# No plain down matrix in a fused scan and mixture-of-experts kernel: two more split down matrices, one more of them on VectorE

## The chip, the cores and the metric

The kernel runs as one program on the 8 cores of one Trainium2 chip (trn2). The metric is device time in microseconds (us) of the slowest core, as the median of several runs.

## What is computed

The reference is one layer in two halves. The first is a selective state-space mixer: the context is projected to 256 channels, convolved with 4 taps, passed through silu, projected to a step width and to the B and C rows, scanned over 256 positions with 16 states a channel, and gated with silu of the layer norm of x. The second half is a mixture of experts:

```
x = x + mixer(ctx, layernorm(x))
h = layernorm(x)
y = swiglu(h, shared)                       # (silu(h @ gate) * (h @ up)) @ down
for e in range(8):
    y = y + swiglu(h, expert e) * expert_w[:, e]     # expert_w: softmax, the best 2 of 8
x = x + y
```

Each gate and up matrix is 256 x 512 and each down matrix 512 x 256, all float32. The kernel computes every expert for every row and multiplies by the routing weight, which is zero for six of the eight.

## The kernel before, in words

Each core owns 128 of the 1024 rows and reads all 27 matrices (9 experts with a gate, an up and a down one; 512 KB each) for itself. An expert is one step i of the last loop; step 0 is the shared one. G5, U5 and D5 stand below for the gate, the up and the down matrix of step 5.

**Precision.** A float32 matmul is slow on TensorE, so most matrices are split: ScalarE casts the raw matrix to a high part (`split_hi`, L576, `w_hi`), and GpSimd subtracts to get the low part (`split_lo`, L733, `w_lo`). TensorE then multiplies three times in the reduced format: high by high, low by high, high by low (`project` for gate and up, L508; `down`, L551). The activations are split too: `xc_hi` and `xc_lo` once, and `hid_hi` (ScalarE, L684) and `hid_lo` (VectorE, L1005) in each step. G0 and U0 are multiplied whole (L488). D1 and D3 (`PLAIN_DOWNS`) are multiplied plain: `down_plain`, L530, four float32 matmuls from `hid_plain`, with no cast, no low part of the matrix and no `hid_lo`. Their raw matrices go to the space of `diag_b`, which is free once the drives of the scan are done.

**Who makes the low parts.** Of the 23 split matrices GpSimd makes 18 low parts, one after the other (`POOL_TURNS`). VectorE makes five (`DVE_LOWS`): in step 2 that of D2, in 3 of U5, in 4 of D4, in 5 of U7, in 7 of D6. It does so in two halves, each of them a copy of the high part to PSUM (L997) and a subtraction from it (L999).

**Order of the last loop.** TensorE multiplies in `ORDER`: in step i G(i), U(i), then turns the product of step i-1 (`turn`, L522), then D(i-2). After step 8 come `turn(8)`, D7 and D8. ScalarE does in step i the tanh (L674), one cast, the high part of the turned hid(i-1) (L684), and up to two casts more; `highs_by(i)` says how many casts there may be by the end of step i. VectorE does in step i: gated(i) (L977), hid(i) (L986), then its low part if the step has one, then `hid_lo` of step i-1 (L1005) if that one is split. TensorE's `turn(i)` waits for hid(i), and D(i) waits for its low part and for `hid_lo(i)`.

**Rings.** `w_raw`, `w_hi` and `w_lo` have 8 places each. The queue of SyncE (L312) asks for raw matrix j of the split ones when the low part of j-8 is made.

**The stage before.** The scan runs in 8 units of 4 states. ScalarE makes a unit's decays (L618), TensorE its drives (L400), VectorE scans it (L837 and L860), GpSimd multiplies by C (`parts`, L742), and TensorE adds up (`add_states`, L422). `HI_IN_UNIT` puts some of the first casts between the decays; `HI_FIRST` says that four are done before the mean of the new x is taken. All low parts of GpSimd follow the last of its parts. Ahead of the scan, `add_step(k, half)` (L356) computes the step widths of channel half k from input half `half`; ScalarE starts `b_t` (L605) once both input halves of k = 0 are in, GpSimd then makes the diagonals (L726), and VectorE makes `du_t` (L817).

Of the kernel before, what the change touches and what calls it, by code (L numbers as in the profile page):

```python
# [5 lines left out]
F32 = mybir.dt.float32  # L6
F32R = mybir.dt.float32r
BF16 = mybir.dt.bfloat16
ALU = mybir.AluOpType
# [16 lines left out]
IC = I // P  # L26
# [9 lines left out]
GATE, UP, DOWN = range(KINDS)  # L36
# [5 lines left out]
RAW = 8  # L42
SPLIT = 8
AHEAD = 6
PLAIN_DOWNS = (1, 3)
RING = 3
PARTS = 4
FIRST_MATS = 3
# [16 lines left out]
PLACE = {m: n for n, m in enumerate(ORDER)}  # L65

WHOLE = [PLACE[0, GATE], PLACE[0, UP]]
PLAIN = {PLACE[i, DOWN]: n for n, i in enumerate(PLAIN_DOWNS)}
SPLITS = [n for n in range(MATS) if n not in WHOLE and n not in PLAIN]
TURN = {n: j for j, n in enumerate(SPLITS)}  # L70
DVE_LOWS = {2: PLACE[2, DOWN], 3: PLACE[5, UP], 4: PLACE[4, DOWN], 5: PLACE[7, UP], 7: PLACE[6, DOWN]}
DVE_TURNS = [TURN[DVE_LOWS[i]] for i in sorted(DVE_LOWS)]
POOL_TURNS = [j for j in range(len(SPLITS)) if j not in DVE_TURNS]
FETCH = WHOLE + SPLITS[:RAW] + sorted(PLAIN) + SPLITS[RAW:]
# [7 lines left out]
def lows_of_hid(i):  # L82

    return sum(d not in PLAIN_DOWNS for d in range(i + 1))


HI_IN_UNIT = [0, 0, 0, 0, 0, 0, 1, 1]
HI_FIRST = 4


# [18 lines left out]
def build(nc, xz, xo, params, dt_w, weights, c_wire, out):  # L109
    with ExitStack() as stack:  # L110
        def sb(name, shape, dt=F32):
            return stack.enter_context(nc.sbuf_tensor(name, shape, dt))

        def sem(name):
            return stack.enter_context(nc.semaphore(name))
# [73 lines left out]
        def flat(buf, i):  # L189
            return buf[:, :, :].rearrange("p n t -> p (n t)")[:, i * I:(i + 1) * I]  # L190
# [3 lines left out]
        hid = [flat(state[0], i) for i in range(2)]  # L194
        w_down = [diag_b[:, :, :, :].rearrange("p b n c -> p (b n c)")[:, i * MAT:(i + 1) * MAT] for i in range(len(PLAIN_DOWNS))]
        hid_hi = [sb(f"hid_hi{i}", [P, IC, P], F32R) for i in range(2)]
        hid_lo = [sb(f"hid_lo{i}", [P, IC, P], F32R) for i in range(2)]
# [29 lines left out]
        ps_hid = bank[6:8]  # L227
# [5 lines left out]
        c_in = [sem(f"c_in{g}") for g in range(GROUPS)]  # L233
        down_in = [sem(f"down_in{i}") for i in PLAIN_DOWNS]
        w_in = [sem(f"w_in{i}") for i in range(RAW)]
# [32 lines left out]
        w_hi_done, w_lo_done, mat_used = sem("w_hi_done"), sem("w_lo_done"), sem("mat_used")  # L268
        hi_moved, dve_lo_done = sem("hi_moved"), sem("dve_lo_done")
        tanh_done, gated_done, hid_done = sem("tanh_done"), sem("gated_done"), sem("hid_done")  # L270
        hidt_done, hid_hi_done, hid_lo_done = sem("hidt_done"), sem("hid_hi_done"), sem("hid_lo_done")
# [46 lines left out]
        def _(pe):  # L318
# [33 lines left out]
            def add_step(k, half):  # L352

                cols = P + NS if k == 0 else P
                for b in range(BLOCKS):
                    mm = nc.tensor.matmul((ps_step[1] if k else ps_step_b)[:, b, :], u2[:, half, b * P:(b + 1) * P],  # L356
                                          step_map[:, half, k, 0:cols], start=False, stop=(half == KH - 1), skip_group_check=True)
                return mm
# [2 lines left out]
            pe.wait_ge(b_cols_done, 1)  # L361
            pe.wait_ge(u_done, 1)
            add_step(0, 0)
            pe.wait_ge(u_done, KH)
            add_step(0, 1).then_inc(dtp_done, 1)
            add_step(1, 0)
            add_step(1, 1).then_inc(dtp_done, 1)
            pe.wait_ge(par2_in, 16)
            for k in range(KH):
# [142 lines left out]
            def turn(i):  # L512

                pe.wait_ge(hid_done, i + 1)
                if i < 2:
                    pe.wait_ge(xc_t_done, KH)
                elif i - 2 in PLAIN_DOWNS:
                    pe.wait_ge(hid_hi_done, i - 1)
# [6 lines left out]
            def down_plain(i):  # L525

                pe.wait_ge(down_in[PLAIN_DOWNS.index(i)], 16)
                pe.wait_ge(hid_hi_done, i + 1)
# [41 lines left out]
        def _(act):  # L570
            def split_hi(j):

                act.wait_ge(w_in[j % RAW], 16 * (j // RAW + 1))
                if j >= SPLIT:
                    act.wait_ge(mat_used, SPLITS[j - SPLIT] + 1)
                nc.scalar.copy(w_hi[j % SPLIT][:, :], w_raw[j % RAW][:, :]).then_inc(w_hi_done, 1)  # L576
# [35 lines left out]
            def decays(u):  # L612
                k, g = UNITS[u]
                if u >= RING:
                    act.wait_ge(scan_done, u - RING + 1)
                for n in range(NG):
                    c = k * NS + g * NG + n
                    ins = nc.scalar.activation(decay[u % RING][:, n, 1:], ps_delta[k][:, 1:WIN], ACT.Exp, scale=a_neg[:, c:c + 1])  # L618
                    if u in (0, len(UNITS) - 1) and n == NG // 2 - 1:
                        ins.then_inc(half_decay_done, 1)  # L620
                ins.then_inc(decay_done, 1)
# [4 lines left out]
            for u, (k, g) in enumerate(UNITS):  # L626
                act.wait_ge(turned_done, k + 1)
                decays(u)
                for _ in range(HI_IN_UNIT[u]):
                    split_hi(split)  # L630
# [60 lines left out]
        def _(pool):  # L691
# [39 lines left out]
            def split_lo(j):  # L731
                pool.wait_ge(w_hi_done, j + 1)
                return nc.gpsimd.tensor_tensor(w_lo[j % SPLIT][:, :], w_raw[j % RAW][:, :],  # L733
                                               w_hi[j % SPLIT][:, :].bitcast(F32), ALU.subtract)

            def parts(u):
                k, g = UNITS[u]
                pool.wait_ge(c_in[g], 16)
                pool.wait_ge(scan_done, u + 1)
                if u >= PARTS:  # L740
                    pool.wait_ge(y_done, u - PARTS + 1)
                nc.gpsimd.tensor_tensor(part[u % PARTS][:, :, :], state[u % RING][:, :, OWN:],  # L742
                                        c_all[:, g * NG:(g + 1) * NG, :], ALU.mult).then_inc(part_done, 1)
# [9 lines left out]
            def gate_of_z():  # L753

                pool.wait_ge(z_done, KH)
                pool.wait_ge(tanh_z_done, 1)
                nc.gpsimd.tensor_tensor(gate2[:, :, :], tanh_z[:, :, :], z[:, :, :], ALU.mult).then_inc(gate2_done, 1)
# [7 lines left out]
            parts(0)  # L765
            parts(1)
            parts(2)
            parts(3)
            gate_of_z()
            parts(4)  # L770
            parts(5)
            parts(6)
            half_of_last_parts()
            for j in POOL_TURNS:
                split_lo(j).then_inc(w_lo_done, 1)

        @block.vector
        def _(dve):
# [144 lines left out]
            y, v, c = rstd[:, KH:], neg_half_v[:, KH:], nr[:, KH:]  # L923
# [50 lines left out]
            for i in range(STEPS + 1):  # L974
                if i < STEPS:
                    dve.wait_ge(tanh_done, i + 1)
                    nc.vector.scalar_tensor_tensor(out=gated[i % 2], in0=tanh_g[i % 2], scalar=1.0, in1=ps_gate[i % 2],  # L977
                                                   op0=ALU.add, op1=ALU.mult).then_inc(gated_done, 1)
                    if i == 0:
                        next(routing)  # L980
                    dve.wait_ge(gated_done, i + 1)
                    dve.wait_ge(mat_used, PLACE[i, UP] + 1)
                    if i >= 2:
                        dve.wait_ge(hidt_done, i - 1)
                    e = EXPERTS[i]
                    nc.vector.scalar_tensor_tensor(out=hid[i % 2], in0=gated[i % 2], scalar=wts[:, e:e + 1],  # L986
                                                   in1=ps_up[i % 2], op0=ALU.mult, op1=ALU.mult).then_inc(hid_done, 1)
                    if i == 0:
                        next(routing, None)
                if i in DVE_LOWS:  # L990
                    j = TURN[DVE_LOWS[i]]
                    dve.wait_ge(w_hi_done, j + 1)
                    for half in range(2):
                        cols = slice(half * I, (half + 1) * I)
                        if half:
                            dve.wait_ge(dve_lo_done, 2 * DVE_TURNS.index(j) + 1)
                        nc.vector.tensor_copy(ps_moved, w_hi[j % SPLIT][:, cols].bitcast(F32)).then_inc(hi_moved, 1)  # L997
                        dve.wait_ge(hi_moved, 2 * DVE_TURNS.index(j) + half + 1)
                        nc.vector.tensor_tensor(w_lo[j % SPLIT][:, cols], w_raw[j % RAW][:, cols], ps_moved,  # L999
                                                ALU.subtract).then_inc(dve_lo_done, 1)  # L1000
                if i >= 1 and i - 1 not in PLAIN_DOWNS:
                    dve.wait_ge(hid_hi_done, i)
                    if i >= 3:
                        dve.wait_ge(mat_used, PLACE[i - 3, DOWN] + 1)
                    nc.vector.tensor_tensor(hid_lo[(i - 1) % 2][:, :, :],  # L1005
                                            ps_hid[(i - 1) % 2].rearrange("p (c t) -> p c t", c=IC),
                                            hid_hi[(i - 1) % 2][:, :, :].bitcast(F32), ALU.subtract).then_inc(hid_lo_done, 1)

            dve.wait_ge(mat_used, MATS)

# [56 lines left out]
```

## Time and profile before

| | |
|---|---|
| median of 3 runs | 82.9 us (82.71 to 82.98) |
| the profiled execution, its own time | 82.91 us |
| its span, slowest core (core 2) | 81.1 us |
| spans of the eight cores | 80.3 to 81.1 us |
| granted TensorE clock, mean of each core | 0.996 to 1.000 |
| busy share of the span | TensorE 94%, weight loads 76%, VectorE 76%, ScalarE 74%, GpSimd 77% |

The span is counted from the first instruction to the last; 1.8 us of the time lie around it. A busy share is an average over stages with different limits. The last loop takes the second half of the span, and there the share of TensorE is full in every slice.

### The profile page before, as it was taken

How to read it: one execution, taken by the hardware profiler on the slowest of the kernel's cores; microseconds unless marked ns; L12 is line 12 of the kernel's file. 1: busy time of each engine (PE TensorE's matmuls, PEld its weight loads, DVE VectorE, ACT ScalarE, POOL GpSimd, SP SyncE). 2: the span in 40 equal slices, each digit the busy share in tenths (PEclk: the TensorE clock that was granted, in tenths of full speed). 3: DMA queues.
4: the chain of work that ended last, by engine and by line, in shares of the span. 5: the costliest groups of instructions: out<-in, count | busy, mean ns of one | idle time of the engine just before them, and what ended most of it. 6: DMA issues, size and time to landing. Idle time of an engine off the chain costs nothing.

```text
span 81.1 us, 1300 instructions; the slowest of 8 cores (80.3 to 81.1 us)
## 1 busy us (share of the span) xinstructions
PE 76.1 (94%) x415; PEld 61.4 (76%) x415; DVE 61.4 (76%) x110; ACT 60.3 (74%) x105; POOL 62.4 (77%) x54
## 2 busy tenths in 40 slices
PE   6998799998999899899999999999999999999970
PEld 2286587886888688664787988879788897989960
DVE  0009949999999999947996579996999962999420
ACT  6036789999999998989889988478775879932200
POOL 5024069989956759999999999999999999996000
PEclk9999999999999999999999999999999999999998
DMA  1799950486069999999788766664999993000001
GB/s 8 188 201 277 281 218 8 65 193 260 0 204 323 293 250 339 380 414 378 273 232 238 226 226 184 222 240 85 343 325 333 271 327 133 0 0 0 0 0 65
DMA packets 5366, 16.23 MB, mean 200 GB/s; under 512 B 600, under 2 KB 1256, under 8 KB 5360
## 3 DMA queue, kind: packets, MB, share of 16 engines
q1 hardware_dynamic: 5360, 16.16, 64.1%
q8 instruction: 3, 0.05, 0.2%
q14 instruction: 3, 0.02, 0.2%
HBM read 16.02 MB, written 0.14 MB: 199 GB/s over the span
## 4 chain that ended last, share of the span: by engine, by line
PE 56%; DVE 1%; issue 1%; DVEq 0%
PE bank L508 14%; PE drives L508 14%; PE drives L551 12%; PE bank L522 5%; PE drives L530 4%; PE drives L488 2%; PE bank L488 2%; PE drives L457 1%; PE drives L452 1%; DVE result L1011 1%; DVE bank L854 0%; PE bank L478 0%; DVE xo_sb L903 0%; PE drives L322 0%; DVE part L847 0%
## 5 line engine op out<-in xcount | busy, mean ns | idle before, releaser
L733 POOL TENSOR_TENSOR w_lo<-w_raw,w_hi 128x1024 fp32r<-128x1024 f32 x18 | 42.4, 2402 | 0.0
L576 ACT CAST w_hi<-w_raw 128x1024 fp32r<-128x1024 f32 x23 | 23.8, 1051 | 1.6 <-DMA w_raw<-weights 1.6
L400 PE MATMUL drives<-diag_b,du_t 128*128 128x256 f32 x64 | 15.3, 385 | 0.6 <-issue 0.6
L400 PEld LDWEIGHTS drives<-diag_b,du_t 128*128 128x128 f32 x64 | 11.6, 190 | 3.0 <-issue 1.3
L837 DVE TENSOR_TENSOR_SCAN state<-decay,drives 128x1024 f32<-128x1024 f32 x6 | 13.4, 2274 | 0.0
L618 ACT ACTIVATE decay<-bank,a_neg 128x255 f32<-128x255 f32 x32 | 12.3, 487 | 0.0
L742 POOL TENSOR_TENSOR part<-state,c_all 128x512 f32<-128x512 f32 x7 | 8.9, 1271 | 2.5 <-DVE state L837 1.6
L674 ACT ACTIVATE decay<-drives,half_scale 128x512 f32<-128x512 f32 x9 | 6.2, 689 | 4.6 <-PE drives L508 4.6
L977 DVE SCALAR_TENSOR_TENSOR decay<-decay,drives 128x512 f32<-128x512 f32 x9 | 6.1, 682 | 3.5 <-ACT decay L674 3.5
L726 POOL TENSOR_TENSOR diag_b<-par,b_t 128x256 f32<-128x256 f32 (+1 forms) x8 | 6.3, 825 | 3.0 <-ACT b_t L606 3.0
L997 DVE COPY drives<-w_hi 128x512 f32<-128x512 f32 x10 | 6.9, 693 | 2.0 <-ACT w_hi L576 1.8
L588 ACT ACT_TABLE_LOAD x6 | 7.7, 1283 | 0.8 <-PEq L1059 0.7
L792 DVE SCALAR_TENSOR_TENSOR conv<-drives,par,conv 128x256 f32<-128x256 f32 x6 | 2.6, 479 | 6.0 <-ACT conv L594 5.9
L999 DVE TENSOR_TENSOR w_lo<-w_raw,drives 128x512 fp32r<-128x512 f32 x10 | 6.9, 686 | 0.3
L986 DVE SCALAR_TENSOR_TENSOR state<-decay,wts,bank 128x512 f32<-128x512 f32 x9 | 6.7, 748 | 0.4
L684 ACT CAST hid_hi<-bank 128x512 fp32r<-128x512 f32 x7 | 4.1, 586 | 3.0 <-PE bank L522 3.0
L322 PE MATMUL drives<-const-bfloat16-1.0 128*128 128x512 bf16 (+1 forms) x13 | 5.0, 501 | 1.4 <-PEq L1059 0.8
L508 PE MATMUL drives<-w_hi,xc_hi 128*128 128x512 f32 x16 | 5.9, 448 | 0.0
L1005 DVE TENSOR_TENSOR hid_lo<-bank,hid_hi 128x512 fp32r<-128x512 f32 x7 | 4.8, 685 | 1.1 <-ACT hid_hi L684 1.1
L522 PE MATMUL bank<-par,state 128*128 128x128 f32 x36 | 5.4, 272 | 0.0
L522 PEld LDWEIGHTS bank<-par,state 128*128 128x128 f32 x36 | 4.5, 139 | 1.1
L508 PE MATMUL bank<-w_hi,xc_hi 128*128 128x512 f32 x16 | 5.0, 396 | 0.0
(130 smaller groups left out, 139.1 us busy)
## 6 DMA issues: line engine op xcount, KB each, us to landing
w_raw<-weights SPq DMA_DIRECT2D x23, 512.0 KB, 7.6
w_whole<-weights SPq DMA_DIRECT2D x2, 512.0 KB, 7.4
c_all<-c_wire SPq DMA_DIRECT2D x4, 256.0 KB, 5.1
diag_b<-weights SPq DMA_DIRECT2D x2, 512.0 KB, 8.6
par<-params SPq DMA_DIRECT2D x1, 262.5 KB, 3.2
xz_sb<-xz SPq DMA_DIRECT2D x1, 256.0 KB, 4.5
xo_sb<-xo SPq DMA_DIRECT2D x1, 128.0 KB, 3.9
out<-result SPq DMA_DIRECT2D x1, 128.0 KB, 1.7
```

What stands on the lines that cost most here:

```text
L400: mm = nc.tensor.matmul(to[:, :, b, :], du_t[:, k, b, :], diag_b[:, b, first:first + some, :], start=(b == 0), stop=True, skip_group_check ...
L508: mm = nc.tensor.matmul(out_bank, x[:, k, :], w[s][:, k * I:(k + 1) * I], start=(t == 0), stop=(t == len(todo) - 1))
L522: mm = nc.tensor.transpose(ps_hid[i % 2][:, c * P:(c + 1) * P], hid[i % 2][:, c * P:(c + 1) * P], ident)
L551: mm = nc.tensor.matmul(ps_out, h[i % 2][:, c, :], w[s][:, c * H:(c + 1) * H], start=(i == 0 and a == 0 and c == 0), stop=(i == STEPS - 1 ...
L576: nc.scalar.copy(w_hi[j % SPLIT][:, :], w_raw[j % RAW][:, :]).then_inc(w_hi_done, 1)
L588: act.preload_act_table_set(name)
L618: ins = nc.scalar.activation(decay[u % RING][:, n, 1:], ps_delta[k][:, 1:WIN], ACT.Exp, scale=a_neg[:, c:c + 1])
L733: return nc.gpsimd.tensor_tensor(w_lo[j % SPLIT][:, :], w_raw[j % RAW][:, :], w_hi[j % SPLIT][:, :].bitcast(F32), ALU.subtract)
L742: nc.gpsimd.tensor_tensor(part[u % PARTS][:, :, :], state[u % RING][:, :, OWN:], c_all[:, g * NG:(g + 1) * NG, :], ALU.mult).then_inc(part ...
L837: nc.vector.tensor_tensor_scan(state[u % RING][:, :, :].rearrange("p n t -> p (n t)"), decay[u % RING][:, :, :].rearrange("p n t -> p (n t ...
L997: nc.vector.tensor_copy(ps_moved, w_hi[j % SPLIT][:, cols].bitcast(F32)).then_inc(hi_moved, 1)
L999: nc.vector.tensor_tensor(w_lo[j % SPLIT][:, cols], w_raw[j % RAW][:, cols], ps_moved, ALU.subtract).then_inc(dve_lo_done, 1)
```

## The change

`PLAIN_DOWNS` becomes empty: D1 and D3 are cast, get low parts (on GpSimd), and their steps get `hid_lo`. There are then 25 split matrices. VectorE takes the low part of D5 as a sixth, in step 6, and `hid_lo` stands ahead of the low part in each step. GpSimd makes 19 low parts, the first of them between parts(2) and parts(3). The casts of the scan stage are one after unit 4 and two after unit 7, where they were one after unit 6 and one after unit 7. `add_step(1, 0)` is put ahead of `add_step(0, 1)`.

```
-PLAIN_DOWNS = (1, 3)
+PLAIN_DOWNS = ()
...
-DVE_LOWS = {2: PLACE[2, DOWN], 3: PLACE[5, UP], 4: PLACE[4, DOWN], 5: PLACE[7, UP], 7: PLACE[6, DOWN]}
+DVE_LOWS = {2: PLACE[2, DOWN], 3: PLACE[5, UP], 4: PLACE[4, DOWN], 5: PLACE[7, UP], 6: PLACE[5, DOWN], 7: PLACE[6, DOWN]}
...
-HI_IN_UNIT = [0, 0, 0, 0, 0, 0, 1, 1]
+HI_IN_UNIT = [0, 0, 0, 0, 1, 0, 0, 2]
...
             add_step(0, 0)
+            add_step(1, 0)
             pe.wait_ge(u_done, KH)
             add_step(0, 1).then_inc(dtp_done, 1)
-            add_step(1, 0)
             add_step(1, 1).then_inc(dtp_done, 1)
...
             parts(2)
+            split_lo(POOL_TURNS[0]).then_inc(w_lo_done, 1)
             parts(3)
...
-            for j in POOL_TURNS:
+            for j in POOL_TURNS[1:]:
                 split_lo(j).then_inc(w_lo_done, 1)
...
+                if i >= 1 and i - 1 not in PLAIN_DOWNS:
+                    dve.wait_ge(hid_hi_done, i)
+                    if i >= 3:
+                        dve.wait_ge(mat_used, PLACE[i - 3, DOWN] + 1)
+                    nc.vector.tensor_tensor(hid_lo[(i - 1) % 2][:, :, :],
...
                 if i in DVE_LOWS:
                     j = TURN[DVE_LOWS[i]]
...
-                if i >= 1 and i - 1 not in PLAIN_DOWNS:
```

On VectorE, step 2 and the start of step 3 stood as follows in the kernel before (`decay1` is gated, `state0` is hid; the number behind `w_hi` is the place in the ring of 8, so that `w_hi1` is the tenth cast).

```order
L977 SCALAR_TENSOR_TENSOR decay1<-decay0,drives0 128x512
L986 SCALAR_TENSOR_TENSOR state0<-decay1,wts,bank4 128x512
L997 COPY drives1<-w_hi1 128x512
L999 TENSOR_TENSOR w_lo1<-w_raw1,drives1 128x512
L997 COPY drives1<-w_hi1 128x512
L999 TENSOR_TENSOR w_lo1<-w_raw1,drives1 128x512
L977 SCALAR_TENSOR_TENSOR decay1<-decay0,drives0 128x512
```

The same stretch of VectorE in the change:

```order
L978 SCALAR_TENSOR_TENSOR decay1<-decay0,drives0 128x512
L987 SCALAR_TENSOR_TENSOR state0<-decay1,wts,bank4 128x512
L995 TENSOR_TENSOR hid_lo1<-bank7,hid_hi1 128x512
L1005 COPY drives1<-w_hi2 128x512
L1007 TENSOR_TENSOR w_lo2<-w_raw2,drives1 128x512
L1005 COPY drives1<-w_hi2 128x512
L1007 TENSOR_TENSOR w_lo2<-w_raw2,drives1 128x512
L978 SCALAR_TENSOR_TENSOR decay1<-decay0,drives0 128x512
```

The step has a `hid_lo` more, and its low part now reads the cast behind the one that it read before, since D1 has taken a place ahead of D2.

On ScalarE, step 2 reads in the change:

```order
L674 ACTIVATE decay0<-drives0,half_scale 128x512
L576 CAST w_hi0<-w_raw0 128x1024
L684 CAST hid_hi1<-bank7 128x512
L576 CAST w_hi1<-w_raw1 128x1024
L576 CAST w_hi2<-w_raw2 128x1024
```

It has the same number of casts as before in this step; `w_hi2`, which VectorE waits for, is the last of its three.

On ScalarE in the scan stage, from the decays of unit 4 to those of unit 7, the pieces of the difference are these (the first and the last row are the decays of units 4 and 7):

```order
 L618 ACTIVATE decay1<-bank7,a_neg 128x255 x4
+L576 CAST w_hi0<-w_raw0 128x1024
 L641 COPY bank4<-c_all 128x256
 L618 ACTIVATE decay2<-bank7,a_neg 128x255 x4
...
 L649 ACTIVATE tanh_z<-z 128x256
 L618 ACTIVATE decay0<-bank7,a_neg 128x255 x4
-L576 CAST w_hi0<-w_raw0 128x1024
 L618 ACTIVATE decay1<-bank7,a_neg 128x255 x4
```

The cast that stood behind the decays of unit 6 (`decay0`) now stands ahead of those of units 5 and 6.

## Rows read from the trace of the kernel before

**Rows 1.** The page, busy time and share of the span

```profile
PE 76.1 (94%) x415; PEld 61.4 (76%) x415; DVE 61.4 (76%) x110; ACT 60.3 (74%) x105; POOL 62.4 (77%) x54
```

**Rows 2.** The chain that ended last, in order of time: start, us, what

```profile
50.05 1.73 PE drives L530 x8
51.77 1.39 PE drives L508 x6
53.17 1.40 PE bank L508 x6
...
75.29 0.44 PE bank L522 x4
75.73 2.81 PE drives L551 x24
```

**Rows 3.** Timeline, steps 2 to 4 on ScalarE and VectorE: start, us, engine

```profile
45.92 2.00 ACT L576 CAST w_hi<-w_raw 128x1024 fp32r<-128x1024 f32 x2
47.01 0.70 DVE L997 COPY drives<-w_hi 128x512 f32<-128x512 f32 x1 [1.18 <-ACT w_hi L576]
...
48.24 0.69 ACT L674 ACTIVATE decay<-drives,half_scale 128x512 f32<-128x512 f32 x1 [0.32 <-PE drives L508]
...
49.80 0.68 DVE L977 SCALAR_TENSOR_TENSOR decay<-decay,drives 128x512 f32<-128x512 f32 x1
...
50.51 0.75 DVE L986 SCALAR_TENSOR_TENSOR state<-decay,wts,bank 128x512 f32<-128x512 f32 x1
...
54.55 0.68 DVE L977 SCALAR_TENSOR_TENSOR decay<-decay,drives 128x512 f32<-128x512 f32 x1
```

**Rows 4.** Timeline, gated(5), gated(6), hid(8) on VectorE and turn(8) on TensorE

```profile
59.40 0.68 DVE L977 SCALAR_TENSOR_TENSOR decay<-decay,drives 128x512 f32<-128x512 f32 x1
...
64.16 0.68 DVE L977 SCALAR_TENSOR_TENSOR decay<-decay,drives 128x512 f32<-128x512 f32 x1
...
73.93 0.75 DVE L986 SCALAR_TENSOR_TENSOR state<-decay,wts,bank 128x512 f32<-128x512 f32 x1
...
75.13 0.60 PE L522 MATMUL bank<-par,state 128*128 128x128 f32 x4
```

**Rows 5.** Timeline of ScalarE, units 5, 6 and 7 of the scan stage

```profile
22.39 1.59 ACT L618 ACTIVATE decay<-bank,a_neg 128x255 f32<-128x255 f32 x4
...
25.09 1.55 ACT L618 ACTIVATE decay<-bank,a_neg 128x255 f32<-128x255 f32 x4
...
26.52 1.06 ACT L576 CAST w_hi<-w_raw 128x1024 fp32r<-128x1024 f32 x1
27.45 1.59 ACT L618 ACTIVATE decay<-bank,a_neg 128x255 f32<-128x255 f32 x4
```

**Rows 6.** One line's instructions (L837), window 27.7 to 28.5: the scan of unit 6

```profile
L837 DVE TENSOR_TENSOR_SCAN state<-decay,drives x1: 2264/2264/2264, 27.5 to 27.5; 128x1024 f32<-128x1024 f32 x1
```

**Rows 7.** The low parts of GpSimd: duration ns min/median/max, first and last start

```profile
L733 POOL TENSOR_TENSOR w_lo<-w_raw,w_hi x18: 2340/2402/2453, 31.8 to 71.8; 128x1024 fp32r<-128x1024 f32 x18
```

**Rows 8.** SyncE's request for raw D6 and its landing; ScalarE's cast of it

```profile
L312 SPq DMA_DIRECT2D w_raw<-weights x1: 328/328/328, 57.7 to 57.7; - x1
DMA to landing us min/median/max: 9.0/9.0/9.0
...
66.78 1.05 ACT L576 CAST w_hi<-w_raw 128x1024 fp32r<-128x1024 f32 x1 [0.60 <-DMA w_raw<-weights]
...
67.73 0.68 ACT L674 ACTIVATE decay<-drives,half_scale 128x512 f32<-128x512 f32 x1
```

**Rows 9.** The same request on core 3, asked for at 57.3

```profile
DMA to landing us min/median/max: 6.5/6.5/6.5
```

**Rows 10.** Timeline ahead of the scan: step widths, `b_t` and `du_t`

```profile
9.11 2.14 PE L356 MATMUL bank<-step_map,u 128*128 128x144 f32 x16
...
10.39 0.27 ACT L605 ACTIVATE b_t<-bank,par 128x16 f32<-128x16 f32 x1
...
12.19 0.42 DVE L817 SCALAR_TENSOR_TENSOR du_t<-drives,delta_t 128x256 f32<-128x256 f32 x1
```

More of the change, by code:

```diff
@@ L989, in _ @@
                         next(routing, None)
+                if i >= 1 and i - 1 not in PLAIN_DOWNS:
[3 more added lines that the diff above has]
+                    nc.vector.tensor_tensor(hid_lo[(i - 1) % 2][:, :, :],
+                                            ps_hid[(i - 1) % 2].rearrange("p (c t) -> p c t", c=IC),
+                                            hid_hi[(i - 1) % 2][:, :, :].bitcast(F32), ALU.subtract).then_inc(hid_lo_done, 1)
                 if i in DVE_LOWS:
@@ L1000, in _ @@
                                                 ALU.subtract).then_inc(dve_lo_done, 1)
-                if i >= 1 and i - 1 not in PLAIN_DOWNS:
[L1002 to L1007, printed above, removed]
             dve.wait_ge(mat_used, MATS)
```

## The prediction

> **What bounds the kernel now.** I read the busy shares first [rows 1]: TensorE has 94%, the three others about 75% each, so TensorE is the likely bound, and each of the others has slack only on average. The chain of waits in order of time [rows 2] says where: from 34 us on it is TensorE alone, without a wait. One step of the last loop is there 1.40 (gate) + 1.40 (up) + 0.44 (turn) + 1.41 (a split down matrix, half of the 2.81 that D7 and D8 take) = 4.65 us. The plain D1 takes 1.73 in place of 1.41. Then the timeline of VectorE [rows 3, 4], because every turn(i) on TensorE waits for its hid(i). A step that has both a low part and `hid_lo` runs on VectorE from 49.80 to 54.55 and from 59.40 to 64.16 without a pause: 4.75 and 4.76 us, **more than TensorE's 4.65**. It survives now because only three such steps exist (3, 5 and 7), with lighter ones between, where VectorE catches up. At the end hid(8) is done at 73.93 + 0.75 = 74.68, and turn(8) starts at 75.13: 0.45 us of slack, no more. What matters is thus not the share but how long VectorE runs at 4.76 a step, and from when.
>
> **The change part by part.**
>
> *Plain down matrices gone.* Two times 1.73 - 1.41 = 0.32 [rows 2]: TensorE has 0.64 us less to do. The row of the plain one is 1.73 us for four matmuls, against 1.41 for twelve in the reduced format. The Trainium skill (FP8 and Floating Point Precision, TensorE Precision Notes) has true FP32 take 4 passes through the array; with one pass for the reduced read that is 16 against 12, or an estimate of 1.88 against 1.41, and 0.94 us less in place of 0.64. The measured 0.64 stands in the sum; either is lost if TensorE waits, which is the next point.
>
> *VectorE.* It gets one more low part (step 6) and two more `hid_lo` (of steps 1 and 3), and all steps from 2 to 7 now hold both. Two things add up:
> 1. The start. In step 2 VectorE waits 1.18 us for ScalarE's cast of D2 and starts at 47.01 [rows 3]; the low part takes it to 49.80, so 2.79. D2 is now the third cast of that step instead of the second, and the two casts of 45.92 end at 47.92. Its low part starts at about 47.96, 0.95 later. `hid_lo(1)`, moved ahead, lies in the gap and costs nothing. gated(3) starts at 47.96 + 2.79 = 50.75. Its tanh is done at 48.93 [rows 3], so from here nothing but VectorE's own work holds VectorE.
> 2. The pace. Steps 3 to 7 take 5 x 4.76 = 23.8 [rows 3, 4], with no light step between. gated(8) starts at 74.55, hid(8) 0.71 later (49.80 to 50.51) and is done 0.75 after that: 76.01. turn(8) can start at about 76.05, against 75.13. What follows on TensorE is unchanged (D7 and D8, 2.81), so the end moves by **+0.92**.
>
> On TensorE this shows as waits, 0.64 + 0.92, about 1.5 us in all. Not all of them stand before turn(8): step 7 starts at 75.13 - 2 x 4.65 - 0.64 = 65.2 and wants the low part of D5 2.80 + 0.44 + 0.47 later, at 68.9. VectorE has it at the end of its step 6, 50.75 + 4 x 4.76 = 69.8. So some 0.9 is waited there, and the rest for D6's low part and hid(8). These are not additional: they are the same lag.
>
> *Scan stage.* A cast takes 0.93 us of ScalarE (26.52 to 27.45) [rows 5]. Moved ahead of unit 5 it puts the decays of unit 6 from 25.09 to 26.02, and they end at 27.57. The scan of unit 6 starts at 27.5 [rows 6] and VectorE's scans follow each other without a gap, so this costs 0 to 0.2; I take 0.1. The decays of unit 7 start at 27.45 as before. Of the two casts behind them one comes from behind a table load, so ScalarE has as much to do as before until the mean of the new x.
>
> *GpSimd.* The cast is put ahead of the decays of unit 5, which start at 22.39 [rows 5], and is done at about 23.1. The first low part takes 2.35 from there and ends at 25.5. parts(3), half as large, takes an estimated 1.2 and ends near 26.7, and the scan of unit 6 needs it at 27.5: 0.8 us of cover. Behind the parts GpSimd has 18 low parts as before, starting with the late scan some 0.2 later, at 32.0. From the first to the last start it needs (71.8 - 31.8) / 17 = 2.353 us each [rows 7]. The tightest is U6, its thirteenth: ready at 62.6, wanted at 63.0. By the median duration of that row, 2.402, it would be 63.2 and TensorE would wait 0.2. The Trainium skill (Perfetto Trace Analysis, GPSIMD Engine Instruction) says to time GpSimd by the spacing of starts and not by the reported duration; by the spacing there is no wait, by the duration a wait that the later ones for VectorE swallow. The last low part ends at 74.4 and is wanted at 76.05 + 0.44 + 1.41 + 0.47 = 78.4.
>
> *Transfers.* D1 and D3 were fetched beside the others at 29.7, into other space. Now they take turns in the ring, and from 53 us on one transfer more has to pass. D6 was asked for at 57.7 and took 9.0; its cast, which stands ahead of tanh(7) on ScalarE, waited 0.60 for it, and tanh(7) started at 67.73 [rows 8]. Now D6 is asked for when GpSimd's twelfth low part is done, at 60.3. If it took 9.0 again, it would land at 69.3, and tanh(7) would end at 71.0, 1.1 later than gated(7) otherwise starts (50.75 + 4 x 4.76 = 69.8, 69.9 with the term above). With fewer ahead of it, it lands in time. So 0 to 1.1; I take 0.2, because on another core the same request took 6.5 [rows 9], and there nothing would wait; the slowest core decides, and which one that is the rows do not tell.
>
> *`add_step` in the other order.* The third of the four ends at 9.11 + 0.75 x 2.14 = 10.72 [rows 10], so `b_t` starts at about 10.8 instead of 10.39. It is hidden: VectorE's `du_t` starts at 12.19, behind work that TensorE does after all four. 0, at most 0.1.
>
> **Sum**: 82.91 + 0.92 + 0.1 + 0.2 = 84.13, against the profiled execution's own time; the median of the runs, 82.9, is the same within 0.01. I say **84.1 us**.
>
> **The rivals.**
>
> *TensorE gets its saving.* Then the time is 82.91 - 0.64 + 0.1 = 82.4. For it: TensorE is the chain now, and its work falls. Against it: hid(8) would have to be done by 74.6 and by the rows comes at 76.0 to 76.1. It decides at 1.5 us over six low parts: each copy and subtraction would have to be 0.06 shorter than its 0.72, or D2's cast would have to come early. Nothing in the rows shows shorter ones. Chance 0.08.
>
> *A little is kept.* The lag is about 0.9 less than I have it (the first low part of VectorE starts as early as before, because the casts get ahead in the scan stage), and the time stays at 82.9 to 83.1. The listing has the casts of step 2 in the same places as before, which speaks against it. Chance 0.06.
>
> *Raw matrices come late.* The ring then runs behind, ScalarE's casts delay tanh and `hid_hi`, and VectorE idles on top of its load: up to 1.1 in place of 0.2, 84.5 to 85.0. For it: such a wait is there now [rows 8], and the request moves 2.6 us later. Chance 0.2.
>
> *GpSimd's early low part holds the scan.* If it takes over 3.15 instead of 2.35 beside the scans, parts(3) is late and every later scan with it; half a us more gives 84.6. Chance 0.03.
>
> *The forecast* keeps 0.63. The rest of the plain matrices (that they stay) is excluded: the listing of the change has no L530 left.
>
> **How the numbers follow.** About 0.3% (0.25 us) is what a measurement here can tell from no change. Slower by over 0.3%: 0.63 + 0.2 + 0.03, and a little of the second rival (its upper part), 0.87. Same: 0.05. Faster: 0.08. The range goes from 83.3 (the forecast with both small terms at zero and the pace 0.1 a step better) to 85.0 (late transfers).
>
> **What would show it.** VectorE without a pause from about 48 us to hid(8), at 4.76 a step; TensorE waiting for L1007 (low part of D5, step 7) and for hid(8); no L530; the first low part of VectorE starting 0.95 later against the start of the loop; the scan of unit 6 about 0.1 late. It would be wrong if TensorE shows no wait in steps 7 and 8, or if VectorE's step takes less than 4.65 us. If tanh(7) is late behind a transfer, the third rival holds.

## The result, and the profile after

The change takes 85.78 us (median of 4 runs, 84.71 to 86.52) against 82.94 for the kernel before beside it: ratio 1.0247, 95% interval 1.0154 to 1.0340, so slower. Every ratio here leaves out slow runs (over 1.5% above the fastest, or with four of the cores at a lowered clock), which in this measurement are 86.22 and 86.52, each with one late core at full clock; the other two average 85.03. A second measurement, beside the experiments, gave 84.94 (4 runs, 84.67 to 85.33) against 82.89: 1.0239 (1.0163 to 1.0315). The profiled execution of the change has an own time of 84.71 us and a span of 82.9. It was forecast at 84.1, with a range up to 85.0. The kernel got slower as forecast, and by VectorE's lag as forecast, but by about 2.05 us where 1.2 was said: 85.03 and 84.94 stand at the upper edge of the range, and the median of all four runs is above it.

Two pictures are needed, because the cores differ. First the timeline of core 2 of the change, the core whose rows of before the prediction used (start, us, engine, line, operation, in brackets the wait ahead of it and what ended it):

```profile
47.97 0.69 DVE L1005 COPY drives<-w_hi 128x512 f32<-128x512 f32 x1 [1.20 <-ACT w_hi L576]
...
50.75 0.68 DVE L978 SCALAR_TENSOR_TENSOR decay<-decay,drives 128x512 f32<-128x512 f32 x1
...
55.51 0.68 DVE L978 SCALAR_TENSOR_TENSOR decay<-decay,drives 128x512 f32<-128x512 f32 x1
...
60.28 0.68 DVE L978 SCALAR_TENSOR_TENSOR decay<-decay,drives 128x512 f32<-128x512 f32 x1
...
65.20 0.68 DVE L978 SCALAR_TENSOR_TENSOR decay<-decay,drives 128x512 f32<-128x512 f32 x1
...
70.09 0.74 PE L551 MATMUL drives<-w_lo,hid_hi 128*128 128x256 f32 x4 [0.92 <-DVE w_lo L1007]
...
75.59 0.75 DVE L987 SCALAR_TENSOR_TENSOR state<-decay,wts,bank 128x512 f32<-128x512 f32 x1
...
76.40 0.66 PE L522 MATMUL bank<-par,state 128*128 128x128 f32 x4 [0.18 <-DVE state L987]
```

This is the forecast's picture, nearly to the hundredth for two steps. The first low part starts 0.96 later than in [rows 3]; gated(3), (4) and (5) stand at 50.75, 55.51 and 60.28, 4.76 and 4.77 apart; TensorE waits 0.92 for the low part of D5 in step 7 and then for hid(8). From step 5 on a little is added (60.28 to 65.20 is 4.92), and hid(8) starts at 75.59 where 75.26 was forecast.

Now the page, which is of core 6, the slowest: busy shares, the chain's shares, and four groups (busy, mean ns | idle before them and what ended it):

```profile
PE 76.0 (92%) x422; PEld 61.2 (74%) x423; DVE 65.5 (79%) x116; ACT 62.0 (75%) x107; POOL 64.9 (78%) x55
...
POOL 26%; DMA 10%; ACT 7%; DVE 7%; PE 6%; issue 3%; ACTq 0%; DVEq 0%
...
L733 POOL TENSOR_TENSOR w_lo<-w_raw,w_hi 128x1024 fp32r<-128x1024 f32 x19 | 45.0, 2394 | 2.2 <-ACT w_hi L576 2.2
L576 ACT CAST w_hi<-w_raw 128x1024 fp32r<-128x1024 f32 x25 | 25.8, 1053 | 4.2 <-DMA w_raw<-weights 4.2
...
L551 PE MATMUL drives<-w_lo,hid_hi 128*128 128x256 f32 x36 | 5.9, 286 | 1.7 <-DVE w_lo L1007 1.7
```

TensorE is still the busiest, with 92% where [rows 1] have 94%, and is down to 6% of the chain, which now runs through GpSimd (26%), **the transfers of raw matrices (10%)** and the casts. The casts waited 4.2 us for raw matrices. The timeline of the same core says where, and what it does to the others:

```profile
60.05 0.68 DVE L978 SCALAR_TENSOR_TENSOR decay<-decay,drives 128x512 f32<-128x512 f32 x1
60.47 1.05 ACT L576 CAST w_hi<-w_raw 128x1024 fp32r<-128x1024 f32 x1 [2.45 <-DMA w_raw<-weights]
...
62.98 0.69 DVE L1005 COPY drives<-w_hi 128x512 f32<-128x512 f32 x1 [0.26 <-ACT w_hi L576]
63.37 1.05 ACT L576 CAST w_hi<-w_raw 128x1024 fp32r<-128x1024 f32 x1 [0.42 <-DMA w_raw<-weights]
...
65.77 0.68 DVE L978 SCALAR_TENSOR_TENSOR decay<-decay,drives 128x512 f32<-128x512 f32 x1
66.30 4.82 POOL L733 TENSOR_TENSOR w_lo<-w_raw,w_hi 128x1024 fp32r<-128x1024 f32 x2 [1.29 <-ACT w_hi L576]
67.62 1.05 ACT L576 CAST w_hi<-w_raw 128x1024 fp32r<-128x1024 f32 x1 [0.93 <-DMA w_raw<-weights]
...
70.66 0.74 PE L551 MATMUL drives<-w_lo,hid_hi 128*128 128x256 f32 x4 [1.68 <-DVE w_lo L1007]
```

A cast waits 2.45 for its transfer, everything behind it on ScalarE is late, and VectorE's step from gated(5) to gated(6) takes 5.72 in place of 4.76. GpSimd then waits 1.29 for a cast. That closes a loop, since GpSimd's low part is what frees a place in the ring for the next request. Counted in order, the cast at 60.47 is the eighteenth, that of G7, and the one at 67.62 is U8's. That of D6, the matrix which the prediction priced, comes after it, at 68.88, and waits 0.21.

One number sums up a core: the time on VectorE from gated(1) to the result. In the kernel before it is 36.98 to 37.00 on all eight cores. In the first profile of the change it is 37.95 on core 1 (41.20 to 79.15), 38.31 on core 2 and 39.00 on core 6 (41.38 to 80.38). In the second it is 37.95 to 37.97 on cores 0, 2, 3 and 5, and 38.52, 38.89, 39.00 and 39.18 on the others. So about 0.97 is added on every core, and 0 to 1.2 more by the core.

### The profile page after: what moved, and what is told of

It is laid out like the page before. It is cut to its first block, busy times and chain, and to the rows that moved or that the text cites. A ratio compares the mean times of both kernels' runs of the same rounds, so it can differ in the third digit from the quotient of the medians.

```text
span 82.9 us, 1327 instructions; the slowest of 8 cores (81.7 to 82.9 us)
## 1 busy us (share of the span) xinstructions
PE 76.0 (92%) x422; PEld 61.2 (74%) x423; DVE 65.5 (79%) x116; ACT 62.0 (75%) x107; POOL 64.9 (78%) x55
## 4 chain that ended last, share of the span: by engine, by line
POOL 26%; DMA 10%; ACT 7%; DVE 7%; PE 6%; issue 3%; ACTq 0%; DVEq 0%
POOL w_lo L733 26%; DMA w_raw<-weights 10%; PE drives L551 3%; ACT w_hi L576 2%; DVE drives L1005 2%; ACT L588 2%; ACT decay L674 1%; PE drives L457 1%; DVE w_lo L1007 1%; DVE state L987 1%; DVE decay L978 1%; DVE hid_lo L995 1%; PE bank L522 1%; ACT hid_hi L684 1%; PE drives L452 1%
## 5 line engine op out<-in xcount | busy, mean ns | idle before, releaser
L733 POOL TENSOR_TENSOR w_lo<-w_raw,w_hi 128x1024 fp32r<-128x1024 f32 x19 | 45.0, 2394 | 2.2 <-ACT w_hi L576 2.2
L576 ACT CAST w_hi<-w_raw 128x1024 fp32r<-128x1024 f32 x25 | 25.8, 1053 | 4.2 <-DMA w_raw<-weights 4.2
L1005 DVE COPY drives<-w_hi 128x512 f32<-128x512 f32 x12 | 8.3, 691 | 1.7 <-ACT w_hi L576 1.5
L1007 DVE TENSOR_TENSOR w_lo<-w_raw,drives 128x512 fp32r<-128x512 f32 x12 | 8.2, 687 | 0.4
L684 ACT CAST hid_hi<-bank 128x512 fp32r<-128x512 f32 x9 | 5.3, 584 | 3.8 <-PE bank L522 3.8
L551 PE MATMUL drives<-w_lo,hid_hi 128*128 128x256 f32 x36 | 5.9, 286 | 1.7 <-DVE w_lo L1007 1.7
L995 DVE TENSOR_TENSOR hid_lo<-bank,hid_hi 128x512 fp32r<-128x512 f32 x9 | 6.2, 688 | 1.5 <-ACT hid_hi L684 1.5
L551 PE MATMUL drives<-w_hi,hid_hi 128*128 128x256 f32 x36 | 6.3, 298 | 0.0
L551 PEld LDWEIGHTS drives<-w_lo,hid_hi 128*128 128x128 f32 x36 | 4.9, 188 | 2.0 <-DVE w_lo L1007 1.9
L551 PE MATMUL drives<-w_hi,hid_lo 128*128 128x256 f32 x36 | 5.7, 279 | 0.0
```

Of the source, the lines that this page charges most:

```text
L551: mm = nc.tensor.matmul(ps_out, h[i % 2][:, c, :], w[s][:, c * H:(c + 1) * H], start=(i == 0 and a == 0 and c == 0), stop=(i == STEPS - 1 ...
```

## The experiments

The two theories: **load** (VectorE's start at 47.96 and its pace of 4.76 are the whole loss) and **transfers** (raw matrices come late because D1 and D3 take turns in the ring). The kernels ran in three groups of four (e1 to e4, f1 to f4, g1 to g4); each ratio is against the kernel before in the same group.

**e1_raw2_beside.** The change, with the raw D1 and D3 in the space that the plain ones had:

```
+BESIDE = [TURN[PLACE[m]] for m in [(1, DOWN), (3, DOWN)]]
...
+        def raw(j):
+            return w_down[BESIDE.index(j)] if j in BESIDE else w_raw[RINGED.index(j) % RAW]
...
+                if j in BESIDE:
+                    sp.wait_ge(drive_done, len(UNITS))
...
+                r = RINGED.index(j)
+                if r >= RAW:
+                    wait_low(sp, RINGED[r - RAW])
```

> The change, with the raw D1 and D3 fetched into the space of diag_b at the end of the scan, as before the change; every later raw matrix is then asked for one or two places earlier. Theory A (VectorE's own pace sets the end): VectorE still runs from its first low part, 0.95 later than before, at 4.76 a step, so the end stays 0.9 above the kernel before: 83.8 to 84.0. Theory B (late raw transfers hold ScalarE and through it the others): the waits of the casts for w_raw fall from over 3 us to under 1.5 and the time falls to 83 or lower. Both together: 83.9, with little left of the casts' waits and the cores within 0.5 of each other.

Measured: 85.23, ratio 1.0060 (1.0016 to 1.0104). The casts waited 1.7 in all for raw matrices on core 0, 0.9 and 0.4 on cores 1 and 3, and not at all on the other five, where the change has 3.0 to 4.2 on every core in its first profile (1.9 to 4.3 in its second). The ratio can't be read as the forecast's, though. In this group the kernel before took 84.67, and TensorE's granted clock fell in the loop. Core 4 by stretches (length; busy time and instructions of TensorE, weight loads, VectorE, ScalarE and GpSimd; granted clock, DMA share, GB/s):

```profile
42.00:53.00 11.00, 11.00 (x60) 9.72 (x59) 8.21 (x13) 9.25 (x12) 11.00 (x5) 0.81 0.72 261
53.00:60.00 7.00, 7.00 (x38) 6.04 (x37) 5.87 (x10) 5.38 (x8) 7.00 (x4) 0.89 0.77 236
60.00:67.00 7.00, 7.00 (x48) 6.26 (x47) 6.79 (x11) 6.25 (x8) 6.41 (x4) 1.00 0.81 269
```

The granted clock was 0.81 and 0.89, between the levels of 1.2 and 2.4 GHz, and TensorE was busy without a gap before it fell (2.00 of 2.00 us from 38 to 40 and again from 40 to 42) and while it was down. A slower TensorE costs the kernel before, which TensorE bounds, more than one that waits for VectorE, so by this argument, which no run tests, the ratios of this group come out too kind to the change. The change itself did not run in it either. I use its timelines and waits only.

**e2_d5_gpsimd.** The change with D5's low part back on GpSimd:

```
-DVE_LOWS = {2: PLACE[2, DOWN], 3: PLACE[5, UP], 4: PLACE[4, DOWN], 5: PLACE[7, UP], 6: PLACE[5, DOWN], 7: PLACE[6, DOWN]}
+DVE_LOWS = {2: PLACE[2, DOWN], 3: PLACE[5, UP], 4: PLACE[4, DOWN], 5: PLACE[7, UP], 7: PLACE[6, DOWN]}
```

> The change, with the low part of D5 back on GpSimd, so that VectorE has one light step (6). Theory A: VectorE catches up in step 6, gated(8) comes 1.5 to 2 us earlier and the end moves to 82.9 to 83.3. Theory B: the transfers are asked for at the same times, the casts wait as long, and the time stays above 84.3. A rival of both: GpSimd, with 19 low parts in its last stretch, becomes late for U8 or D8 and TensorE waits for it, 83.5 to 84.

Measured: 84.69, ratio 0.9968 (0.9917 to 1.0020) in that group. Core 4 had the full clock and shows the load theory at work. gated(6) stood at 64.46 and gated(7) at 68.16, only 3.70 later, with a wait for ScalarE in that step: the light step gives VectorE back what it had lost. Its gated(1) to result was 37.38, where the change has 37.95 at the least. The casts still waited 2.8 there, and 3.2 on core 0, whose stretch was 38.22. So the load is one cause, and the transfers remain without it.

**e3_u4_in_step2.** The change, with VectorE on U4 instead of D2 in step 2, so that its first cast is there early:

```
-DVE_LOWS = {2: PLACE[2, DOWN], 3: PLACE[5, UP], 4: PLACE[4, DOWN], 5: PLACE[7, UP], 6: PLACE[5, DOWN], 7: PLACE[6, DOWN]}
+DVE_LOWS = {2: PLACE[4, UP], 3: PLACE[5, UP], 4: PLACE[4, DOWN], 5: PLACE[7, UP], 6: PLACE[5, DOWN], 7: PLACE[6, DOWN]}
```

> The change, with VectorE making the low part of U4 in step 2 (the second cast of the step) and GpSimd that of D2. Theory A: the first low part starts 0.95 earlier, the lag is that much smaller through the loop, and the time falls by 0.9 against the change: 83.8 to 84.2. Theory B: no difference from the change, 84.7 or more.

Measured: 86.07, ratio 1.0110 (0.9954 to 1.0266). Core 1, which had the full clock, took 38.91 from gated(1) to the result, no less than the change's 37.95 to 39.18. Core 0 shows why:

```profile
49.62 0.68 DVE L978 SCALAR_TENSOR_TENSOR decay<-decay,drives 128x512 f32<-128x512 f32 x1
...
54.38 0.68 DVE L978 SCALAR_TENSOR_TENSOR decay<-decay,drives 128x512 f32<-128x512 f32 x1
57.46 1.05 ACT L576 CAST w_hi<-w_raw 128x1024 fp32r<-128x1024 f32 x1 [1.37 <-DMA w_raw<-weights]
58.55 0.69 DVE L1005 COPY drives<-w_hi 128x512 f32<-128x512 f32 x1 [2.10 <-ACT w_hi L576]
61.33 0.68 DVE L978 SCALAR_TENSOR_TENSOR decay<-decay,drives 128x512 f32<-128x512 f32 x1
```

gated(3) and gated(4) do come a us earlier, as asked for; then VectorE waits 2.10 for the cast of D4, whose raw matrix was 1.37 late. An early VectorE runs into the transfers. Not all of that wait is theirs: g4 below has no late transfer, and 0.6 of it stays.

**e4_scan_stage_alone** is the kernel before with only the edits ahead of the loop (the order of `add_step` too):

```
-HI_IN_UNIT = [0, 0, 0, 0, 0, 0, 1, 1]
+HI_IN_UNIT = [0, 0, 0, 0, 1, 0, 0, 2]
...
+            split_lo(POOL_TURNS[0]).then_inc(w_lo_done, 1)
...
-            for j in POOL_TURNS:
+            for j in POOL_TURNS[1:]:
```

> The kernel before, with only the three edits ahead of the last loop: casts behind units 4 and 7, GpSimd's first low part ahead of parts(3), add_step in the other order. Theory A and B both give these edits 0.1 us, by the decays of unit 6: 83.0, which can't be told from no change. If the early low part holds the scan: 83.4 or more. If the earlier raw request of U4 is worth something: 82.8 or less.

Measured: 84.87 against 84.67, with the lowered clock, so inconclusive; g3 repeats it at the full clock.

**f1_change_again** is the change unchanged, as the yardstick of its group.

> The change itself, beside the kernel before on this chip. Both theories: slower by 1 to 2.5 us where TensorE has its full clock in both. Where the clock is lowered for both, TensorE is the bound in more of the loop, VectorE's lag costs less, and the difference shrinks to 0.5 to 1.5 us.

Measured: 84.94, 1.0239, as told above.

**f2_raw4_beside.** As e1, with four raw matrices beside the ring, so that more is fetched before the loop:

```
-BESIDE = [TURN[PLACE[m]] for m in [(1, DOWN), (3, DOWN)]]
+BESIDE = [TURN[PLACE[m]] for m in [(1, DOWN), (2, DOWN), (3, DOWN), (4, DOWN)]]
```

> The change, with the raw D1 to D4 in the space of diag_b and not in the ring, so that every raw matrix of the last steps is asked for about 5 us earlier. Theory A: no wait of a cast for w_raw is left, and the end still lies 0.9 above the kernel before on cores of the same clock, as VectorE goes on at 4.75 a step. Theory B: with no late transfer the time is that of the kernel before or less.

Measured: 84.04, ratio 1.0119 (1.0055 to 1.0184) (the median is 83.99 without one run of 91.35). No cast waits for a raw matrix on any core, and gated(1) to result is **37.96 to 37.99 on all eight**. Core 2:

```profile
62.82 0.30 PEld L520 LDWEIGHTS bank<-w_lo,xc_hi 128*128 128x128 f32 x2 [0.32 <-POOL w_lo L749]
...
69.80 0.54 PEld L563 LDWEIGHTS drives<-w_lo,hid_hi 128*128 128x128 f32 x4 [0.89 <-DVE w_lo L1023]
69.80 0.74 PE L563 MATMUL drives<-w_lo,hid_hi 128*128 128x256 f32 x4 [0.68 <-DVE w_lo L1023]
...
75.93 0.42 PEld L534 LDWEIGHTS bank<-par,state 128*128 128x128 f32 x4 [0.38 <-DVE state L1003]
75.94 0.66 PE L534 MATMUL bank<-par,state 128*128 128x128 f32 x4 [0.18 <-DVE state L1003]
```

The matmuls (PE) show the same two waits as in the change (its L551 and L522 are L563 and L534 here); the weight loads in front of them (PEld) show a small third one, for GpSimd's low part of U6, which the change has too. This splits the loss. Load: 37.97 - 37.00 = 0.97. Transfers: 84.94 - 83.99 = 0.95. With the 0.17 of the scan edits (g3) the two make 2.09, against the 2.05 measured. Where the room on the DMA engines was, the stretches of core 1 show; first the change (f1):

```profile
42.00:53.00 11.00, 11.00 (x66) 9.48 (x64) 8.62 (x14) 9.92 (x13) 11.00 (x5) 1.00 0.69 214
53.00:60.00 7.00, 7.00 (x46) 6.17 (x45) 6.76 (x11) 4.75 (x7) 7.00 (x4) 1.00 0.87 254
60.00:67.00 7.00, 7.00 (x42) 5.91 (x42) 6.70 (x11) 5.44 (x7) 6.14 (x4) 1.00 1.02 303
```

and with four beside the ring (f2):

```profile
42.00:53.00 11.00, 11.00 (x65) 9.47 (x64) 8.65 (x14) 10.07 (x14) 11.00 (x6) 1.00 0.99 342
53.00:60.00 7.00, 7.00 (x48) 6.27 (x48) 6.79 (x11) 6.26 (x8) 7.00 (x4) 1.00 0.83 263
60.00:67.00 7.00, 7.00 (x40) 5.79 (x39) 6.83 (x11) 6.03 (x9) 7.00 (x4) 1.00 0.48 160
```

The ring of the change leaves the engines a third idle until 53 us and has them full, share 1.02 at 303 GB/s, from 60 on. The Trainium skill (Trainium Architecture — The Big Picture, What this means for kernel authors) gives about 360 GB/s of HBM bandwidth per core; 303 and 342 at a full share are somewhat below it, while one stretch of 2 us elsewhere is above it (422 on core 4 of e1, from 44 to 46). With four beside the ring the same bytes pass early, and the last stretch is half empty.

**f3_all_raw4.** Everything at once: f2, D5's low part on GpSimd, and U4 in step 2 (beside f2):

```
-DVE_LOWS = {2: PLACE[2, DOWN], 3: PLACE[5, UP], 4: PLACE[4, DOWN], 5: PLACE[7, UP], 6: PLACE[5, DOWN], 7: PLACE[6, DOWN]}
+DVE_LOWS = {2: PLACE[4, UP], 3: PLACE[5, UP], 4: PLACE[4, DOWN], 5: PLACE[7, UP], 7: PLACE[6, DOWN]}
```

> The change with all three relieved: raw D1 to D4 beside the ring, the low part of D5 on GpSimd, VectorE on U4 instead of D2 in step 2. If lag and transfers are all that eats TensorE's saving, the last loop is TensorE's alone again and the time is 0.4 to 0.6 under the kernel before at the same clock (82.3 to 82.5 where that has 82.9). If GpSimd's 19 low parts in one stretch bind, 82.9 to 83.5.

Measured: 82.73, ratio 0.9989 (0.9957 to 1.0021), gated(1) to result 36.74 to 36.80. The time lies between the two that were expected. The chain of core 7 in order of time (start, us, what) is TensorE alone again, with no plain D1:

```profile
50.09 1.40 PE drives L563 x12
...
62.16 1.51 PE bank L520 x6
...
71.55 1.61 PE bank L520 x6
...
75.44 2.90 PE drives L563 x24
```

So the 0.64 is there: 37.00 - 0.64 = 36.36. The rest of the way to those 36.77 or so is what the chain's longer rows have over 1.40, 1.40 and 2.81, that is 0.11 + 0.21 + 0.09 = 0.41. In the first two the weight loads waited for GpSimd's low parts of U6 (0.28) and U8 (0.36). The late 19 of GpSimd's now 20 low parts start from 32.0 to 74.6 us: (74.6 - 32.0) / 18 = 2.37 each. That GpSimd has become the bound is what g1 shows below.

**f4_d3_split_only.** The kernel before with the scan edits and `PLAIN_DOWNS = (1,)`: one more split matrix, no low part more on VectorE.

```
-PLAIN_DOWNS = (1, 3)
+PLAIN_DOWNS = (1,)
```

> The change with D1 left plain and only D3 split: D2's cast is the second of its step again, 24 raw matrices in the ring instead of 25, and VectorE still has six low parts, but step 2 without hid_lo. Theory A: the first low part starts 0.95 earlier, the lag at hid(8) is about 0 instead of 0.9, TensorE keeps little of its 0.32: within 0.3 of the kernel before. Theory B: one late transfer less, 0.3 to 0.6 above the kernel before.

The expectation describes another kernel than the one that ran: this one is built on the kernel before, so VectorE has five low parts and makes `hid_lo` behind them. Measured: 83.60, ratio 1.0083 (1.0057 to 1.0109), gated(1) to result 37.54 to 37.60. No cast waited for a raw matrix on any core, so the expected cause of a loss, a late transfer, was not there. Core 0, step 4:

```profile
55.33 2.00 ACT L576 CAST w_hi<-w_raw 128x1024 fp32r<-128x1024 f32 x2
...
57.37 0.69 DVE L998 COPY drives<-w_hi 128x512 f32<-128x512 f32 x1 [1.54 <-ACT w_hi L576]
...
60.15 0.68 DVE L1006 TENSOR_TENSOR hid_lo<-bank,hid_hi 128x512 fp32r<-128x512 f32 x1
...
60.89 0.74 PE L551 MATMUL drives<-w_hi,hid_lo 128*128 128x256 f32 x4 [0.50 <-DVE hid_lo L1006]
```

The new cast of D3 puts D4's cast second of the pair, VectorE starts D4's low part some 0.95 later against its step than it did (it waited 0.60 there in the kernel before, now 1.54), and `hid_lo(3)`, which in this kernel stands behind the low part, is late for TensorE. It is the forecast's "start" a second time, one step on and by itself. In the change `hid_lo` stands ahead of the low part, and this wait does not occur.

**g1_u6_in_step4** and **g2_d6_gpsimd** are f3 with other choices of which low parts VectorE makes. g1 beside f3, and then g2 beside g1:

```
-DVE_LOWS = {2: PLACE[4, UP], 3: PLACE[5, UP], 4: PLACE[4, DOWN], 5: PLACE[7, UP], 7: PLACE[6, DOWN]}
+DVE_LOWS = {2: PLACE[4, UP], 3: PLACE[5, UP], 4: PLACE[6, UP], 5: PLACE[7, UP], 7: PLACE[6, DOWN]}
```

```
-DVE_LOWS = {2: PLACE[4, UP], 3: PLACE[5, UP], 4: PLACE[6, UP], 5: PLACE[7, UP], 7: PLACE[6, DOWN]}
+DVE_LOWS = {2: PLACE[4, UP], 3: PLACE[5, UP], 4: PLACE[6, UP], 5: PLACE[7, UP], 6: PLACE[5, DOWN]}
```

> All three reliefs of f3, and VectorE takes the low part of U6 in step 4 instead of that of D4, which goes to GpSimd. In f3 TensorE still waited 0.1 for GpSimd's U6 and 0.2 for its U8, and VectorE 0.6 for the cast of D4. If GpSimd's lateness is what ate the saving in f3, the first of these waits and VectorE's are gone: from gated(1) to the result 36.6 to 36.7 us instead of 36.8 (37.0 in the kernel before), time 0.2 to 0.4 under the kernel before. If something else ate it, no change against f3.

> As g1, but VectorE takes D5 in step 6 and GpSimd D6, so that GpSimd's U8 comes one place earlier. GpSimd's waits should be gone; VectorE's D5 is ready at about the moment TensorE wants it. If it makes it: 36.4 to 36.6 from gated(1) to the result, 0.4 to 0.6 under the kernel before. If VectorE's lag binds again at D5: a wait of up to 0.5 for its low part in step 7, and the time of g1 or above.

Measured: g1 82.78, ratio 1.0021 (0.9992 to 1.0049), gated(1) to result 36.74 to 36.83; g2 82.83, 1.0008 (0.9993 to 1.0023), 36.75 to 36.83. Neither gained what was hoped for; both are as f3. The chain of g1 names the bound in one row (start, us, what):

```profile
38.80 33.28 POOL w_lo L749 x14
...
75.14 2.91 PE drives L563 x24
```

Fourteen low parts of GpSimd in a row, 33.28 / 14 = 2.38 each, then TensorE. Which matrix goes to which engine only moves the wait, since GpSimd's number stays the same. The 0.2 us that the loop gains here is given back ahead of it (g3).

**g3_scan_stage_alone** is e4 again, at full clock.

> The kernel before with only the three edits ahead of the last loop, here where the clock is full (if this chip gives it). By the forecast the scan of unit 6 starts 0.1 later and all behind it: 83.0, and the last loop itself unchanged at 37.0 from gated(1) to the result. If GpSimd's early low part holds the scan: 83.4.

Measured: 83.00 against 82.77, ratio 1.0020 (1.0004 to 1.0036), by the ratio 0.17 us, and gated(1) to result unchanged at 36.98 to 37.00. The scan edits cost that much ahead of the loop and nothing in it.

**g4_u4_raw4** is f2 with U4 in step 2: six low parts on VectorE, transfers early, an early start.

> f2 (raw D1 to D4 beside the ring) with VectorE on U4 instead of D2 in step 2, all six low parts kept on VectorE. Repeats e3 without the late transfers. Theory A: the first low part starts 0.95 earlier, 0.6 of it is given back in step 4 where D4's is the third cast, and the rest is gained at the end: 0.3 to 0.4 under f2, 83.6 to 83.8. If the lag at the start did not matter: as f2, 84.0.

Measured: 83.88 (83.73 without one run of 91.58), ratio 1.0125 (1.0100 to 1.0150), gated(1) to result 37.73 or 37.74 on every core. That is 0.24 less than f2, where the 0.95 of the start was to be had. VectorE waited 0.9 in all for casts, 0.6 of it for D4's in step 4: an earlier VectorE finds the next cast not there. TensorE still waited 0.5 for D5's low part.

## Why the prediction was right and where it missed

*Plain matrices gone, 0.64, not realised.* Right in the change. f3 shows the 0.64 as soon as VectorE and the transfers are out of the way. By the 4 passes of the Trainium skill (FP8 and Floating Point Precision, TensorE Precision Notes) the saving would have been 0.94, and f3's gated(1) to result 37.00 - 0.94 + 0.41 = 36.47; 36.74 to 36.80 was measured, so the row's 0.64 holds.

*VectorE, +0.92.* Right in mechanism and size: 0.97 on every core without late transfers (f2), with the start 0.96 later and a pace of 4.76. The wait in step 7 was forecast at 0.9 and is 0.92 on core 2 and 0.68 in f2. The waits recorded at the matmuls add up to less than TensorE loses, 0.68 + 0.18 in f2 against 0.64 + 0.97 = 1.61. The starts show the rest. On core 2 of f2 it is 4.79 from turn(4) to turn(5) (58.61 to 63.40), where a step without a wait has 4.64; 5.60 from turn(6) to turn(7) (68.05 to 73.65); and 2.29 from there to turn(8), where the kernel before has 1.85. That is 0.15 + 0.96 + 0.44 = 1.55 of the 1.61, and the weight loads in front of the three places record 0.32, 0.89 and 0.38.

*Scan stage, +0.1.* 0.17 by g3, inside the 0 to 0.2 that was given, though its interval (0.03 to 0.30) goes beyond.

*GpSimd's early low part, 0.* Right. It ran from 22.92 to 25.28 on core 6, parts(3) followed at 25.24 and ended at 26.51, where 26.7 was estimated. For U6, the tightest of its late ones, the weight load of TensorE waited 0.26 for GpSimd on core 2 (at 62.89) and the matmuls behind it show no wait. The Trainium skill (Perfetto Trace Analysis, GPSIMD Engine Instruction) wants GpSimd timed by the spacing of starts, by which no wait was to come here; by the duration it was to be 0.2. The trace lies between: f2's step from turn(4) to turn(5), just told, is 0.15 longer. VectorE's lag, which comes later, swallows it.

*`add_step`, 0.* `b_t` starts at 10.49 on core 6 instead of 10.39, and nothing later shows it.

***Transfers, 0.2 out of 0 to 1.1.* This is the step that failed**, in its size and in the matrix that it looked at. The term measured 0.95 (f1 - f2); the first measurement agrees, 85.03 - 82.94 - 0.97 - 0.17 = 0.95. D6 was asked for at 60.3 and took 8.6 on core 6 and 7.3 on core 1, close to the 9.0 and 6.5 of [rows 8, 9], and its own cast waited 0.21 and not at all. But I priced D6 alone, and took the gentle one of two landings. In the run three to six casts wait in the loop on each core, the first of them between 56.4 and 61.6 us, and D6 was not even asked for until 60.0 to 60.5; each late one delays GpSimd and so the next request. Where a lag enters differs by the core: at gated(6) on core 6 of the first profile, at gated(7) on core 1, the slowest, of the second:

```profile
67.85 1.05 ACT L576 CAST w_hi<-w_raw 128x1024 fp32r<-128x1024 f32 x1 [1.58 <-DMA w_raw<-weights]
69.10 1.04 ACT L576 CAST w_hi<-w_raw 128x1024 fp32r<-128x1024 f32 x1 [0.20 <-DMA w_raw<-weights]
70.05 0.68 ACT L674 ACTIVATE decay<-drives,half_scale 128x512 f32<-128x512 f32 x1
...
70.76 0.69 DVE L978 SCALAR_TENSOR_TENSOR decay<-decay,drives 128x512 f32<-128x512 f32 x1 [0.84 <-ACT decay L674]
```

The casts are U8's and D6's, and gated(7) waits 0.84 for tanh(7) behind them. That is the sign which the prediction gave for its third rival.

The fuller reason was in the trace of before, and I had not read it. Its core 2 by stretches:

```profile
53.00:60.00 7.00, 7.00 (x42) 6.03 (x41) 6.23 (x10) 5.62 (x7) 7.00 (x4) 1.00 0.71 238
60.00:67.00 7.00, 7.00 (x40) 6.05 (x39) 6.04 (x10) 5.16 (x8) 7.00 (x4) 1.00 1.01 314
```

From 60 to 67 us the DMA engines already had a share of 1.01, with 314 GB/s. One transfer more in a full stretch then costs, as an estimate, at most its own time, 0.524 MB / 314 GB/s = 1.7 us, less the slack of the ring, so the term should have been 0 to 1.7. The slack is real: in the kernel before the casts waited 0 to 2.65 us a core and nothing was lost, and core 2 of f1 had a share of 1.00 from 60 to 67 and took 37.96. The slowest core decides the time: the eight of f1 are late by 0.46 on average and the time by 0.95. That is the third rival, given 0.2: it came on top of the forecast's lag. In the time it stayed within the 1.1 that I took as the most there could be; on the worst core it was 1.2.

What is not settled: why a given core is late in one execution and not in the next. The cores differ from run to run (core 1 had 37.95 in the first profile and 39.18 in the second), and no experiment here varied what the other cores read. Nor is it shown what made a core late in the runs of 86.22 and 86.52, of which there is no trace.

*The rival "TensorE gets its saving"* failed at hid(8), as the rows said. Even with that mended (f3, g1, g2) nothing measurable is won, because the wait passes on to GpSimd. None of these versions beats the kernel before.

## What to carry to other kernels

A saving on the engine that bounds is worth only as much as the second engine's slack in that very stretch: compare the time per step of each (here 4.65 against 4.76), not the shares of the span. Before adding a transfer, read the DMA share of the stretch in which it has to pass, and not one landing time; if the stretch is full, reckon with a price of up to the transfer's own time (estimated at 1.7 us here, measured at 0.95), and on eight cores the slowest sets it. And when a list of casts grows by one, look who waits for the one that moves back a place.

## What the runs showed of the hardware

- With transfers out of the way the eight cores agree to 0.03 us over 38 us (37.96 to 37.99 in f2; the kernel before, whose transfers cost it nothing, has 36.98 to 37.00). At full clock nearly all of the spread between cores, up to 1.2 us, came in with late transfers.
- In the first group TensorE's clock was granted at 0.965 on average on four cores of the kernel before, and it took 84.67 instead of 82.9 us. In e1's core 4, whose mean was 0.966 too, the clock was down to 0.81 from 42 to 53 us, a stretch in which TensorE had been busy without a gap; in e2, of the same group, cores 0, 1, 4 and 5 kept 1.000. What decides which cores are lowered is not shown.
- A wait recorded at a matmul can be shorter than what TensorE loses: 0.68 against 0.96 for D5 in step 7 of f2, where the weight load records 0.89.
